# A gated cross-attention block with a ternary feed-forward: the sum over the down weights' last quarter as one share instead of two halves

**Trace summary.** One profiled execution on the slowest core, in us unless ns is written; L12 is line 12 of the kernel. 1 busy time (PEld: TensorE's weight loads), 2 busy tenths in 40 slices (PEclk: granted clock), 3 DMA queues, 4 the chain that ended last, 5 costly groups with the idle time before them and its releaser, 6 DMA issues.

```text
span 83.5 us, 1228 instructions; the slowest of 8 cores (83.1 to 83.5 us)
## 1 busy us (share of the span) xinstructions
PE 63.8 (76%) x348; PEld 43.4 (52%) x348; DVE 68.0 (81%) x153; ACT 67.7 (81%) x110; POOL 48.7 (58%) x69
## 2 busy tenths in 40 slices
PE   0000297896699989979999999999899695997940
PEld 0000386692255446855547787664656484546920
DVE  2017997999995889899999989899998998888640
ACT  1669288899991999999999979997899999888200
POOL 4000499989993998995013007919999649933000
PEclk9999999999999999999999999999999999999999
DMA  0968999999999999999999100000000000000133
GB/s 0 289 149 255 332 345 294 318 361 365 357 314 330 330 349 365 365 310 338 326 357 365 51 0 0 0 0 8 0 0 0 0 0 0 0 0 4 48 114 97
DMA packets 3465, 14.89 MB, mean 178 GB/s; under 512 B 386, under 2 KB 1154, under 8 KB 1922
## 3 DMA queue, kind: packets, MB, share of 16 engines
q1 hardware_dynamic: 3312, 14.75, 53.2%
q10 hardware_dynamic: 146, 0.07, 0.3%
HBM read 14.29 MB, written 0.52 MB: 177 GB/s over the span
## 4 chain that ended last, share of the span: by engine, by line
PE 37%; ACT 20%; DVE 17%; POOL 9%; issue 7%; DMA 5%; SPq 0%; DVEq 0%; ACTq 0%
ACT ternary L473 12%; PE bank L1206 10%; POOL ctx_sb L372 9%; PE bank L1273 8%; PE bank L1162 6%; DMA x_sb<-own_dram 5%; PE bank L1133 3%; PE bank L1245 3%; PE bank L1238 3%; DVE cam L703 2%; ACT hi L559 2%; DVE lo L867 2%; DVE cols L758 2%; PE bank L1169 1%; PE bank L1260 1%
## 5 line engine op out<-in xcount | busy, mean ns | idle before, releaser
L473 ACT ACTIVATE ternary<-raw 128x2048 bf16<-128x2048 f32 (+1 forms) x12 | 19.4, 1620 | 0.0
L1206 PE MATMUL bank<-ternary,xqT 128*128 128x512 bf16 x64 | 15.3, 380 | 0.1
L390 POOL TENSOR_SCALAR ternary<-ternary 128x2048 bf16<-128x2048 int16 (+1 forms) x6 | 10.9, 1816 | 6.8 <-DVE ternary L796 4.7
L478 ACT ACTIVATE ternary<-raw,cols 128x2048 int16<-128x2048 f32 (+1 forms) x7 | 11.5, 1637 | 2.6 <-DVE cols L788 2.6
L1162 PE MATMUL bank<-ctx_sb,stage 128*128 128x512 f32 x16 | 8.1, 617 | 1.8 <-POOL ctx_sb L372 1.8
L385 POOL TENSOR_SCALAR ternary<-raw,cols 128x2048 int16<-128x2048 f32 x4 | 8.4, 2097 | 1.4 <-DVE cols L788 1.4
L1206 PEld LDWEIGHTS bank<-ternary,xqT 128*128 128x128 bf16 x64 | 5.9, 98 | 6.3 <-ACT stage L552 0.5
L1114 PE MATMUL bank<-ident,cam 128*128 128x128 f32 x2 | 0.9, 460 | 9.9 <-DVE cam L703 9.8
L1273 PE MATMUL bank<-ternary,raw 128*128 128x256 bf16 (+1 forms) x48 | 7.8, 307 | 0.8 <-ACT raw L573 0.8
L417 POOL TENSOR_TENSOR raw<-raw 128x512 f32<-128x512 f32 x4 | 6.9, 1741 | 1.8 <-DVE raw L889 1.8
L372 POOL TENSOR_SCALAR ctx_sb<-ctx_sb,cols 128x128 f32<-128x128 f32 x16 | 7.4, 482 | 0.2 <-DVE ctx_sb L748 0.2
(11 more groups left out here) (128 smaller groups left out, 166.5 us busy)
## 6 DMA issues: line engine op xcount, KB each, us to landing
raw<-w_gate_dram SPq DMA_DIRECT2D x4, 1024.0 KB, 13.3
raw<-w_up_dram SPq DMA_DIRECT2D x4, 1024.0 KB, 24.2
raw<-w_down_dram SPq DMA_DIRECT2D x4, 1024.0 KB, 32.5
ctx_sb<-own_dram SPq DMA_DIRECT2D x4, 256.0 KB, 6.4
x_sb<-own_dram SPq DMA_DIRECT2D x2, 256.0 KB, 3.9
out_dram<-x_sb SPq DMA_DIRECT2D x4, 128.0 KB, 2.4
ident<-identity_dram ACTq DMA_DIRECT2D x1, 64.0 KB, 3.5
had<-hadamard_dram SPq DMA_DIRECT2D x1, 64.0 KB, 6.8
```

The source lines that it names most:

```text
L390: pool.tensor_scalar(piece(ternary, m, i), piece(quotient, m, i), 1.0, -1.0, ALU.min, ALU.max).then_inc(ternary_done[m][i], 1)
L473: act.activation(share(ternary, m, i), share(raw, m, i), ACT.Abs, accum_out=wpart[:, SHARES * m + i:SHARES * m + i + 1]).then_inc(summed[" ...
L478: act.activation(piece(quotient, m, i), piece(raw, m, i), ACT.Copy, scale=winv[:, m:m + 1]).then_inc(rounded["scalar"][m], 1)
L1206: last = pe.matmul(dst[:, :], xqT[:, k, P * t:P * (t + 1)], ternary[:, m, at:at + D], start=(k == 0), stop=(k == KB - 1))
```

**Starting point.**

| | before |
|---|---|
| median of three runs | 86.69 us (85.33 to 87.61) |
| profiled execution | 85.35 us, span 83.5 us |
| TensorE matmul busy | 63.8 us, 76% of the span |
| VectorE busy | 68.0 us, 81% |
| ScalarE busy | 67.7 us, 81% |
| GpSimd busy | 48.7 us, 58% |
| chain that ended last | TensorE 37%, ScalarE 20%, VectorE 17%, GpSimd 9% |
| its largest line | ScalarE, the sums of absolute weights (L473), 12% |
| L473, all three matrices | 12 activations, 19.4 us, 1620 ns mean |
| span on the 8 cores | 83.1 to 83.5 us |

**Computes.**

```python
def weight_quant(w):
    scale = jnp.clip(jnp.mean(jnp.abs(w)), EPS)
    return jnp.clip(jnp.round(w / scale), -1.0, 1.0) * scale

def h_bitlinear(x, w):
    xq = act_quant(fwht(x))          # Hadamard transform, then 8-bit codes by the row's maximum
    wq = weight_quant(w)
    return jnp.einsum('bsh,oh->bso', xq, wq)

# x: (4, 512, 512); w_gate, w_up: (2048, 512); w_down: (512, 2048)
x = x + tanh(g_xattn[0]) * attention_product(layernorm(x), ctx_2048)   # both quantised to fp8 in blocks
h = layernorm(x)
gate, up = h_bitlinear(h, w_gate), h_bitlinear(h, w_up)
x = x + tanh(g_ffn[0]) * h_bitlinear(silu(gate) * up, w_down)
```

**Patch.** The down weights have four shares, each a whole quarter. ScalarE's program loses the call `w_abs(2, 4)` between `high_part(2)` and `high_part(3)`, and `w_abs(2, 3)`, behind `high_part(3)`, covers 128 x 2048 instead of 128 x 1024. The product with the ones and VectorE's reduction take as many columns as there are shares. The gate and up weights keep their five.

```diff
 SUMMED_BY = (("vector", "scalar", "scalar", "scalar", "vector"),
              ("scalar", "scalar", "scalar", "vector", "scalar"),
-             ("scalar", "scalar", "scalar", "scalar", "scalar"))
+             ("scalar", "scalar", "scalar", "scalar"))
...
         def share(t, m, i):
 
             half = QW // 2
-            first, size = (QW * i, QW) if i < QUARTERS - 1 else (QW * (QUARTERS - 1) + half * (i - QUARTERS + 1), half)
+            whole = i < QUARTERS - 1 or len(SUMMED_BY[m]) == QUARTERS
+            first, size = (QW * i, QW) if whole else (QW * (QUARTERS - 1) + half * (i - QUARTERS + 1), half)
             return t[:, m, first:first + size]
...
             w_abs(2, 1)
             high_part(2)
-            w_abs(2, 4)
             high_part(3)
             w_abs(2, 3)
             w_abs(2, 0)
...
-                dve.tensor_reduce(wsum[:, m:m + 1], tiny_w[:, SHARES * m:SHARES * (m + 1)], AX_X, ALU.add).then_inc(wsum_done, 1)
+                own = slice(SHARES * m, SHARES * m + len(SUMMED_BY[m]))
+                dve.tensor_reduce(wsum[:, m:m + 1], tiny_w[:, own], AX_X, ALU.add).then_inc(wsum_done, 1)
...
-                pe.matmul(tiny_w[:, SHARES * m:SHARES * (m + 1)], ones[:, :], wpart[:, SHARES * m:SHARES * (m + 1)],
+                own = slice(SHARES * m, SHARES * m + len(SUMMED_BY[m]))
+                pe.matmul(tiny_w[:, own], ones[:, :], wpart[:, own],
                           start=True, stop=True).then_inc(wspread_done, 1)
```

**Effect.** Slower: a run takes 1.4% more time than it did.

The kernel after took 86.35 us in the median (85.99 to 86.92, 4 runs). Beside the kernel before on the same chip the ratio is 1.0136, with a 95% interval from 1.0097 to 1.0174: about 1.2 us slower, where 0.6 us were forecast. The mean span of the eight cores says the same as the ratio: 84.07 us after, 82.93 us over 19 executions of the kernel before that were taken beside the first experiments, 1.14 us less.

A forecast was written before the change was run, and what follows sets the result against it. ScalarE's queue was taken as the bound: 1.89 - 1.05 - 0.15 = 0.69 us delay behind high_part(3), less little VectorE slack, moves the end about 0.6 us, giving 87.2 us, between 85.7 and 88.3.

The forecast's parts named there:

- The hole in ScalarE's queue: Between high_part(2) and high_part(3): transposes ending at 50.02 us hold high_part(3), only 0.15 us earlier, some 0.8 us new idle.
- The delay of the sums and of the low part: Behind high_part(3): second full sum and high_part(4) 0.69 us later; VectorE, taking it up, has at most 0.1 us slack.
- The steps behind keep their order, so the end moves by about 0.6 us: VectorE's means, ScalarE's rounding and the rotations keep their order; the end moves about 0.6 us, 0.7% of the span.
- No change of the clock: Whole kernel: full clock throughout, as the profile page grants it; no size given.
- The way back that was named as a risk, that a wait further down absorbs the delay: Further down, a wait ended by another engine absorbs the shift; only 0.20 us saved remains: 86.5 us, not slower.
- The time itself: Whole kernel after the change: 87.2 us, between 85.7 and 88.3; chance 0.91 of staying within 2%.

The follow-up runs named there:

- the first experiments: Half sum left out of the kernel before; GpSimd's last_bit(0, 3) cut to 8 columns in kernels after and before: ratios 0.9982, 1.0073, 0.999.

**Why the prediction was right about the direction and half of the size.**

**The main cause.** The change took a half sum of 1.04 us out of a place on ScalarE's queue where the engine then waits anyway, and lengthened by 0.84 us (1.89 - 1.05) a sum that the chain goes through. That delayed VectorE's next step, low_part(4), by 0.73 us. Behind it VectorE runs `last_bit(0, 2)`, the last addition or subtraction of a Hadamard transform on a block of 128 x 512, while GpSimd runs two instructions of the same kind. The delay put VectorE's behind the start of GpSimd's second one instead of in front of it, and it took 1.51 us instead of 1.00. Together ScalarE's rounding of the down weights began 1.23 us later (13.82 against 12.59 us from the first down sum), and the kernel's time rose by 1.36%, about 1.2 us. With the half sum only moved behind high_part(3), five shares kept, the rounding began as late (13.81 to 13.83 us).

**The hole in ScalarE's queue: right.** The prediction said that high_part(3) could not move up, since the transposes that it reads end only then, and that it would gain 0.15 us and leave 0.8 us of idle time. It gained 0.14 us and ScalarE waited 0.79 us. With the half sum left out and the other half not lengthened, 1.04 us less work on ScalarE gave a ratio to the kernel before of 0.9982 (0.9939 to 1.0025), and the time from the first down sum to the rounding stayed at 12.58 to 12.60 us.

**The delay of the sums and of the low part: right.** The sums behind high_part(3), and with them VectorE's low_part(4), were to come 0.69 us later; both came 0.73 us later. Little slack was expected on VectorE, at most 0.1 us, and there was next to none.

**The steps behind keep their order, so the end moves by about 0.6 us: wrong.** This is the step that failed. VectorE's own order was kept, but not the order between VectorE and GpSimd. The `last_bit(0, 2)` between the low part and the mean was taken as a block of fixed length that is only pushed along. Before the change it took 1.00 us where VectorE's `last_bit(0, 0)`, of the same kind and shape, took 0.69, and that excess was a wait already. With GpSimd's second last bit cut from 512 to 8 columns in the kernel after, VectorE's took 0.68 us, the time from the first down sum to the rounding fell from 13.82 to 12.99 us and the ratio to the kernel before from 1.0136 (1.0097 to 1.0174) to 1.0073 (1.0042 to 1.0105). The two intervals overlap a little; the traces, in which all eight cores show the fall, settle it. The same cut in the kernel before changed nothing (ratio 0.999, 0.9943 to 1.0038; VectorE's still 1.00 us), because there it waited for GpSimd's first instruction. The term missed in the sum is 0.51 us.

The Trainium skill states the rule in "SBUF — State Buffer", section "Who interferes with whom": a VectorE instruction with two SBUF inputs contends with a GpSimd instruction that reads SBUF, over ports that one engine at a time holds, for a whole instruction. By that rule the low part, with one input in PSUM, should not be touched. The trace agrees: the low part takes 0.69 us in all these kernels while GpSimd is at work, and `last_bit`, with two inputs in SBUF, takes 0.68 to 1.51 us.

**No change of the clock: right.** The mean granted clock was 0.993 to 1.000 on the cores before and 0.995 to 1.000 after.

**The way back that was named as a risk, that a wait further down absorbs the delay: it did not happen.** From the rounding to the last output instruction it took 21.47 us before and 21.49 us after, so the delay was passed on whole.

**The time itself.** 87.2 us was forecast, with 85.7 to 88.3 as the range, and 86.35 us measured. The figure came out above the measured one although the forecast slowdown was too small. It was built on the median of 86.69 us of three scattered runs, to which 0.6 us add up to 87.3 and not 87.2, and later runs of the kernel before lay lower (25 runs with a median of 85.32 us). A start that was too high and a slowdown that was too small partly cancel, so that 87.2 lies within 1 us of the measured time is in part luck. The ratio of 1.0136 is the measure of the change.

**What to carry to other kernels.**

Before moving or merging work on the engine that sets the end, look at what the next instruction waits for without it: work that stands in a wait costs only what sticks out of it, and the same work behind the wait costs its full length. In this kernel 1.04 us in the hole held high_part(3) up by 0.14 us, which a wait of VectorE hid, and 0.84 us more behind it cost 0.73 us and a collision. When a delay is passed along a chain, compare each instruction on it with its twins of the same shape: one that takes longer (1.00 against 0.69 us) may already be waiting for another engine, as here, and then its end is set by that engine and not by its own start.

**What the runs showed of the hardware that was not expected.**

- Between GpSimd's two adjoining instructions the waiting VectorE instruction got in: it began at 57.31 us, GpSimd's first ended at 57.76, VectorE's ended at 58.31, and GpSimd's second, whose record begins at 57.72, took 1.74 us instead of the 1.26 us that it took where VectorE came behind it.
- An instruction of 8 columns on GpSimd took 647 ns when VectorE's was ahead and 198 ns when it was not, so the records on both engines include the wait for the other. A busy engine in the profile is then partly one that stands.
- The low part started 10.35 us (half sum left out), 10.48 (before), 11.21 (after) and 11.39 us (half sum moved behind high_part(3)) after the first down sum. These four starts gave only two starts of the rounding, 12.59 us after the first down sum for the first two and 13.82 us for the others.
